# The product inside a chunk of a state-space layer: one full-width matmul per head, or two on half the array's columns

## The diff under test

Each head's matmul becomes two, with weight columns 0 to 63 and 64 to 127 of `lm`, which write output rows 0 to 63 and 64 to 127. The heads go upwards, and the 32 extra columns are gone. All 128 rows are still contracted.

```diff
-                for m in range(HALF - 1, -1, -1):
-                    lead = 32 if m else 0
-                    lo = m * HEAD - lead
-                    hi = (m + 1) * HEAD
-                    last = nc.tensor.matmul(diag_ps[:, lo:hi], lm[:, h * HALF + m, c, :],
-                                            xd[:, c, h * 512 + lo:h * 512 + hi], start=True, stop=True)
+                for m in range(HALF):
+                    cols = slice(m * HEAD, (m + 1) * HEAD)
+                    for r in (0, P // 2):
+                        last = nc.tensor.matmul(diag_ps[r:r + P // 2, cols], lm[:, h * HALF + m, c, r:r + P // 2],
+                                                xd[:, c, h * 512 + m * HEAD:h * 512 + (m + 1) * HEAD],
+                                                start=True, stop=True)
                 last.then_inc(S["diag_done"], 1)
```

## What the kernel has to compute

```python
Lm = jnp.exp(segsum(A))
Y_diag = jnp.einsum('bcln,bcsn,bhcls,bcshp->bclhp', C, B, Lm, x)
...
Y_off = jnp.einsum('bcln,bchpn,bhcl->bclhp', C, states, sdo)
return (Y_diag + Y_off).reshape(b, L, h, p)
```

## Where the time went without the edit

| | |
|---|---|
| median of three runs | 2846.18 us |
| the profiled execution: span | 2847.7 us |
| PE busy | 2630.9 us (92%) |
| PE weight load busy | 2091.8 us (73%) |
| DVE, ACT, POOL busy | 1998.7, 1499.1, 1459.6 us |
| weight loads of `diag` | 2048, mean 192 ns, 248.6 us busy |
| matmuls of `diag` | 2048 records, mean 271 ns, 242.4 us busy |

### One profiled run, no edit

How to read it: one execution, slowest core, us unless ns; L and a number is a source line. 1 busy time by engine, 2 the same in 40 slices (tenths; PEclk the granted TensorE clock), 3 DMA queues, 4 the chain that set the end, 5 groups by cost and what they waited for, 6 DMA issues and landing times.

```text
span 2847.7 us, 50761 instructions
## 1 busy us (share of the span) xinstructions
PE 2630.9 (92%) x14450; PEld 2091.8 (73%) x14450; DVE 1998.7 (70%) x3773; ACT 1499.1 (53%) x3804; POOL 1459.6 (51%) x2525
## 2 busy tenths in 40 slices
PE   6999999978999999999999999999999999999998
PEld 4777777766777777777777777777777777777776
DVE  4666777757677777777777777777776677777765
ACT  4555555545555555555555555555555555555553
POOL 2222222215565555555556666566665665555555
PEclk9999999998999999999999999999999999999999
DMA  5222222220000000000000011100000100000000
GB/s 186 85 78 76 86 88 88 88 81 30 31 30 29 29 29 29 29 29 29 29 29 29 29 37 37 37 29 29 29 29 29 37 29 29 29 29 29 29 22 30
DMA packets 76416, 127.82 MB, mean 45 GB/s; under 512 B 7780, under 2 KB 24164, under 8 KB 75876
## 3 DMA queue, kind: packets, MB, share of 16 engines
q1 hardware_dynamic: 76388, 127.48, 12.8%
HBM read 77.14 MB, written 50.33 MB: 45 GB/s over the span
## 4 chain that ended last, share of the span: by engine, by line
issue 35%; POOL 26%; DVE 8%; PE 5%; ACT 2%; POOLq 1%; DVEq 1%; ACTq 0%
POOL s_x_tok L732 10%; POOL ahead_w_in_raw L722 6%; DVE ahead_w_in_raw L1073 3%; PE s_off_ps L1306 3%; POOL s_x_tok L761 3%; POOL s_state L753 3%; POOL s_edges L709 2%; POOL s_x_tok L769 2%; DVE s_sp L1124 1%; DVE s_y_lo L1155 1%; POOL s_raw L702 1%; PE s_proj L1306 1%; PE s_cum_ps L1446 1%; DVE s_sp L1125 1%; DVE s_sp L1128 1%
## 5 line engine op out<-in xcount | busy, mean ns | idle before, releaser
L1073 DVE SCALAR_TENSOR_TENSOR ahead_w_in_raw<-s_raw,ahead_taps,ahead_w_in_raw 128x256 f32<-128x256 f32 x960 | 499.4, 520 | 253.1 <-ACT ahead_w_in_raw L886 246.3
L702 POOL TENSOR_TENSOR s_raw<-s_edges,s_keep_now 128x3 f32<-128x3 f32 x320 | 90.1, 286 | 596.7 <-DVE ahead_w_in_raw L1073 589.8
L1306 PE MATMUL s_proj<-s_x_hi,s_w_hi 128*128 128x256 f32 x1280 | 380.8, 298 | 0.0
L1306 PE MATMUL s_proj<-s_x_lo,s_w_hi 128*128 128x256 f32 x1280 | 361.8, 283 | 0.0
L1306 PE MATMUL s_proj<-s_x_hi,s_w_lo 128*128 128x256 f32 x1280 | 360.7, 282 | 0.0
L917 ACT ACTIVATE ahead_w_in_raw<-s_cum_ps,s_cum 128x128 f32<-128x128 f32 x1024 | 292.0, 378 | 52.7 <-PE s_cum_ps L1346 52.7
L732 POOL TENSOR_TENSOR s_x_tok<-s_x_tok,s_head_params 128x128 f32<-128x128 f32 x512 | 299.7, 609 | 0.0
L722 POOL TENSOR_TENSOR ahead_w_in_raw<-ahead_w_in_raw,s_tail_decay 128x128 f32<-128x128 f32 x512 | 252.7, 515 | 83.3 <-DVE ahead_w_in_raw L1099 82.4
L1395 PEld LDWEIGHTS s_diag_ps<-ahead_w_in_raw 128*128 128x128 f32 x2048 | 248.6, 192 | 48.7 <-issue 45.9
L1306 PEld LDWEIGHTS s_proj<-s_x_hi,s_w_hi 128*128 128x128 f32 x1280 | 243.4, 190 | 6.8 <-issue 0.4
L1306 PEld LDWEIGHTS s_proj<-s_x_lo,s_w_hi 128*128 128x128 f32 x1280 | 243.8, 190 | 1.5
(11 more groups left out here) (209 smaller groups left out, 7172.6 us busy)
## 6 DMA issues: line engine op xcount, KB each, us to landing
f_u<-in_L_attn_u SPq DMA_DIRECT2D x16, 1024.0 KB, 5.3
x_cols<-f_xt SPq DMA_DIRECT2D x16, 1024.0 KB, 4.2
s_x<-x_cols SPq DMA_DIRECT2D x32, 512.0 KB, 3.7
s_gate<-gate_rows SPq DMA_DIRECT2D x32, 512.0 KB, 4.1
s_residual<-in_L_attn_u SPq DMA_DIRECT2D x32, 512.0 KB, 4.9
out<-s_gate SPq DMA_DIRECT2D x31, 512.0 KB, 2.7
gate_rows<-f_tg SPq DMA_DIRECT2D x15, 1024.0 KB, 4.3
ahead_w_in_raw<-in_L_attn_W_in SPq DMA_DIRECT2D x4, 1160.0 KB, 11.3
```

Of the source, the lines that this page charges most:

```text
L702: nc.gpsimd.tensor_tensor(raw[:, q % 2, 0:N_TAP - 1], edges[:, j, :], keep_now[:, :].to_broadcast([P, N_TAP - 1]), ALU.mult)\
L1073: nc.vector.scalar_tensor_tensor(acc[:, q % 2, :], raw[:, q % 2, t:t + T], taps[:, j, t:t + 1], acc[:, q % 2, :], ALU.mult, ALU.add).then_ ...
L1306: last = nc.tensor.matmul(out, a(k), b(k), start=(k == 0 and j == 0), stop=(k == blocks - 1 and j == 2))
```

## Forecast, written ahead of the run

The prediction took TensorE to be the bound where the change acts and added 35 us for slower turns (17 to 50 us over 128 turns), giving 2880 us, 8 in 10 between 2795 and 2970 us.

## Measured

Run time went up by 1.2%.

After the change the median is 2886.7 us (2883.36 to 2890.87), against 2853.15 us for the kernel before in the same comparison. The ratio is 1.0121, with a 95% interval of 1.0089 to 1.0153: slower by about 1.2%.

A forecast was written before the change was run, and what follows sets the result against it.

The forecast's parts named there:

- slower by over 1%: Case for the whole kernel's time, chance 0.50, against 0.27 for within 1% and 0.23 for faster by over 1%.
- The sum: Over 128 turns, 0.15 to 0.45 us more each, the first of four half hidden: 17 to 50 us, taken as 35.
- TensorE is the bound where the change acts: At the product: TensorE 92% busy, DVE waited 0.5 us; only an addition at a tile's first turn is partly hidden.
- loads still go one after another, so a turn takes 1.9 to 2.2 us: In each turn: 32 records at 0.053 us plus 5 to 15 ns per extra instruction, so 0.15 to 0.45 us more.
- The way to the other side: In each turn: halves side by side, turn about 1.1 us; 128 times 0.6 us less, three quarters counting, gives 2785 us.

The follow-up runs named there:

- a short turn at full width: Kernel before, full width, with 5 matmuls in a turn instead of 8, three heads using their neighbour's decay matrix: 2866.72 us, ratio 1.0071.

## Looking back

### Why the prediction came near, for a reason that did not hold

**The main cause.** The kernel after is slower because TensorE's granted clock falls to half (1.2 GHz) more often, and it does so in the main because the change also dropped the 32 extra columns that all but one matmul of a turn streamed (a turn is the eight heads of one chunk and half, and a tile has four). With those columns dropped alone, at full width, the kernel took 1.0101 times the time before (interval 1.006 to 1.0142), most or all of the 1.0121 of the whole change. With the matmuls split but the columns kept it took 0.9975 times (0.9945 to 1.0005). The stretches at half clock last about 3.4 us; from 700 us on, where the tiles of the scan run, the traces record 7 before, 32 after, 22 with the columns dropped alone and 5 with the split alone. Each makes its tile about 1.7 us longer, half of those 3.4 us: 67.8 us without, 69.5 us with one, 71.07 us with two.

Longer idle time of TensorE is not needed for this, and was not enough by itself. With the columns dropped alone its wait behind the first turn stayed at 1.44 us and the clock fell; with the split alone that wait grew to 1.74 us and the clock did not fall. (A wait of 2.08 us, as after the change, was not tried with the columns kept; it may add to the loss.) Half-width matmuls as such and the upward order of the heads are not the cause either: with five of eight heads of the changed turn multiplied once more, which keeps both, the kernel took 2850.22 us, 1.0009 times the time before (0.9994 to 1.0025).

The clock accounts for the times of all runs. In 62 executions whose clock was recorded, of the kernels before and after and of five variants, a straight line through span against mean granted clock is missed by at most 5.7 us; it gives 26 us for each 0.01 of the clock, 2848 us at 0.988 and 2887 us at 0.973. How long a turn of the inner product takes (1.06 to 1.73 us in these kernels) has no place in it. The fit says what the clock costs, not what lowers it.

**The time: right, by luck.** The forecast was 2880 us, with a range of 2795 to 2970 us and "slower by over 1%" as the likeliest case; measured were 2886.7 us. The sum added 35 us for slower turns. In fact the 128 turns got 82 us shorter in all (0.64 us each), none of that reached the time, and the clock, which the sum does not have, added about as much as the turns were to add (2886.7 us against 2853.15 us in the same comparison).

**The step "TensorE is the bound where the change acts": wrong.** It rested on TensorE's 92% of busy time, and on DVE having waited only 0.5 us for this product. A busy share over the span does not say who sets the pace of a tile, and a consumer that hardly waits means that the product comes early, not that its producer is the bound. The line that told it was TensorE's own wait behind the first turn (1.44 us for the end of the convolution on DVE), which the prediction used only to hide half of an addition there: it grew to 2.08 us, and the next instruction started no sooner. At the end of the tile TensorE's wait for DVE's low halves of the input went from 0.26 to 1.49 us. GpSimd's product for the state, no wait before, was waited for 0.6 us in each tile. Tiles without a lowered clock take 67.83 us before and 67.80 us after, though TensorE spends four times 0.64 us less on the product in each. Which instructions of the other engines set the 67.8 us was not isolated.

**The step "loads still go one after another, so a turn takes 1.9 to 2.2 us": wrong in sign.** A turn fell from 1.73 to 1.09 us: 32 records (an f32 matmul leaves two in the trace), 0.034 us each, so two halves together need 0.068 us where one full-width record took 0.108 us. At full width a turn takes 1.73 us with 64 moving columns as with 96, so the columns do not set its pace; that the weight load does, as the prediction read it, fits this. In one turn of the kernel after (1810.61 to 1811.70 us) the matmuls are busy for all 1.09 us and the weight loads for 1.02 us, and the records of the loads last 138 ns each on average, four times the 0.034 us between them: loads overlap with matmuls and with each other. The Trainium skill, TensorEngine Tiling (Array Packing), Key Properties, says that different tiles, which there are parts of the array, can load weights and multiply in parallel. The trace agrees with its 0.068 us a pair. The Trainium skill, TensorE: Matmul & The Clock Gate, section LDWEIGHTS (loading the stationary operand), gives a load the number of its columns divided by 1.2, in ns. For 128 columns that is 107 ns, and the trace before agrees with 108 ns a record; 32 loads of 64 columns one after another would by an estimate from this page need 1.7 us, and the trace shows 1.09 us.

**The way to the other side: its mechanism came true, its time did not.** It said that the halves load and multiply side by side, so that a turn falls to about 1.1 us and the kernel to 2785 us. The turn did fall to 1.09 us, but the 0.64 us saved became waits for DVE and GpSimd, where the prediction let three quarters of it count. The split alone, without the loss of clock, took 2843.65 us, 0.9975 times the time before (0.9945 to 1.0005).

**What was left out: the clock.** The prediction read rightly that the 96 moving columns do not set a turn's pace. It then gave the dropping of 32 of them no term at all, without a reason, and that drop alone made the kernel 1.0% slower.

**What stays open.** Counted for each half of the array, the kernel before and the two variants that stream as many moving columns in a turn as it, or more, had medians of 2843.65 to 2853.15 us; the three kernels that stream fewer in every turn took 2866.72 to 2886.7 us. Within these three the columns are equally many and the times are not: 2866.72 us with a short turn at full width, 2875.26 us with the columns dropped alone, 2886.7 us after the change. With the change in the first two turns of a tile alone, 2879.82 us were measured, not half the loss, and the executions of that kernel differ by 36 us. Single executions of the kernel before lose clock too (up to 2871.57 us at 0.980, where others took 2840 us at 0.991). So dropping the columns makes the falls more frequent; why the clock falls behind some tiles and not behind others is not shown.

### What to carry to other kernels

Before pricing a shorter instruction, look at the next instruction of the same engine that waits for another one: if it already waits, the gain may end there, as the 0.64 us a turn did here at a busy share of 92%. Columns streamed under a weight load took no time here (1.73 us a turn with and without them), and dropping them still lowered the granted clock; compare the clock and the length of single iterations, with and without a lowered stretch, before explaining a difference of one or two per cent. When a change carries two edits, time each alone.

### What was not expected of the hardware

- In f32, a record of 64 weight and 64 moving columns in each half of the array takes 0.068 us for the pair (1.09 us for 32 records), with 96 moving columns 0.089 us (1.42 us for 32); one record of 128 weight columns takes 0.108 us with 64 or 96 moving columns alike (1.73 us for 16).
- In front of a half-width turn there is a little more time: from the start of `new_state` to the start of the product it is 0.95 us after the change (2717.08 to 2718.03) and 0.86 us before (1794.22 to 1795.08). The cause was not looked for.
- The same product at full width with 32 extra columns per matmul ran at a mean clock of 0.988 instead of 0.978, though both kernels show the same wait behind the first turn (1.44 us).
